# Row maxima of two neighbouring score tiles in one instruction, over two adjacent PSUM banks

### What is the reference?

```python
x = x + 0.5 * _L0_ffn_ref(_layernorm(x), Wq, Wk, Wv, Wo, Wff)
x = x + _L0_attn_ref(_layernorm(x), ...)
x = x + 0.5 * _L0_ffn_ref(_layernorm(x), Wq, Wk, Wv, Wo, Wff)
...

def _L0_ffn_ref(x, Wq, Wk, Wv, Wo, Wff):          # 16 heads of 8
    q, k, v = split_heads(x @ Wq), split_heads(x @ Wk), split_heads(x @ Wv)
    scores = jnp.einsum('bqd,bkd->bkq', q, k) / jnp.sqrt(D)
    attn = softmax(scores, axis=-1)
    out = jnp.einsum('bkq,bkv->bqv', attn, v)
    z = l2_normalize(merge_heads(out) @ Wo)
    return gelu(l2_normalize(z @ Wff))
```

### What does the change do?

The step `f_max` of an even tile now takes the maxima of that tile and the next one in a single instruction over two adjacent banks (128 x 2 x 512), and waits for both scores; the step of an odd tile does nothing. It also waits until the exponentials that read the two places of the maxima sixteen tiles earlier are done. Ring banks are given out by a new rule: an f score pair gets two neighbours, and where the next bank is the last of the ring, that one is left out. TensorE's order is rewritten so that the two tiles of a pair stand together, with nothing between them that isn't an f score. The orders of the other engines are as before.

```diff
 STAGE1_PE = """
-    f_xT:0 f_q:0 f_k:0 f_v:0 a_weights:0 w4:0.0-2 f_xT:1 f_q:1 f_k:1 f_v:1 f_scores:0.0-14 f_av:0.0-1 f_scores:0.15-21
-    f_av:0.2-3 f_scores:0.22-30 f_av:0.4-5 f_scores:0.31-38 f_av:0.6-7 f_scores:0.39-45 f_av:0.8-9 f_scores:0.46-54
-    f_av:0.10-11 f_scores:0.55-62 f_av:0.12-13 f_scores:0.63 f_scores:1.0-5 f_av:0.14-15 f_scores:1.6-11 wo:0
...
+    f_xT:0 f_q:0 f_k:0 f_v:0 a_weights:0 w4:0.0-2 f_xT:1 f_q:1 f_k:1 f_v:1 f_scores:0.0-15 f_av:0.0-1 f_scores:0.16-21
+    f_av:0.2-3 f_scores:0.22-31 f_av:0.4-5 f_scores:0.32-39 f_av:0.6-7 f_scores:0.40-45 f_av:0.8-9 f_scores:0.46-55
+    f_av:0.10-11 f_scores:0.56-63 f_av:0.12-13 f_scores:1.0-5 f_av:0.14-15 f_scores:1.6-11 wo:0 f_scores:1.12-15
+    f_av:1.0-1 zT:0 f_scores:1.16-19 ff:0 f_scores:1.20-21 f_av:1.2 f_scores:1.22-23 f_av:1.3 f_scores:1.24-31 a_xT:0
...
+    a_scores:1.38-39 a_av:1.9-10 f_scores:2.0-5 a_av:1.11 f_scores:2.6-7 a_av:1.12 uT:1.2 a_av:1.13 f_scores:2.8-9
+    a_av:1.14 f_scores:2.10-11 a_av:1.15 f_scores:2.12-15 f_av:2.0 uT:1.3 f_av:2.1 cT:1 f_scores:2.16-19 a_wo:1
+    f_scores:2.20-21 f_av:2.2-3 f_scores:2.22-29 f_av:2.4-5 f_scores:2.30-37 f_av:2.6 f_xT:3 f_av:2.7 f_scores:2.38-39
+    f_q:3 f_k:3 f_v:3 f_scores:2.40-45 f_av:2.8-9 f_scores:2.46-55 f_av:2.10 f_scores:2.56-57 f_av:2.11
+    f_scores:2.58-63 f_av:2.12-13 f_scores:3.0-7 f_av:2.14 f_scores:3.8-9 f_av:2.15 f_scores:3.10-13 wo:2
+    f_scores:3.14-15 f_av:3.0 zT:2 f_scores:3.16-17 f_av:3.1 ff:2 f_scores:3.18-21 f_av:3.2-3 f_scores:3.22-31
+    f_av:3.4-5 f_scores:3.32-39 f_av:3.6-7 f_scores:3.40-47 f_av:3.8-9 f_scores:3.48-55 f_av:3.10 f_scores:3.56-57
+    f_av:3.11 f_scores:3.58-63 f_av:3.12-15 wo:3 zT:3 ff:3 q_xT:0
 """
...
 def ring_banks():
 
-    banks = {}
+    banks, at = {}, 0
     for step in steps(STAGE1_PE):
-        if step[0] in RING_STEPS:
-            banks[step] = len(banks) % RING
+        name, n, i = step
+        if name not in RING_STEPS or step in banks:
+            continue
+        if name == "f_scores":
+            at += at % RING == RING - 1
+            banks[name, n, i + 1] = (at + 1) % RING
+        banks[step] = at % RING
+        at += 2 if name == "f_scores" else 1
     return banks
...
             def f_maxima(n, r):
 
-                dve.wait_ge(f_sc_pe, 64 * n + r + 1)
-                dve.tensor_reduce(f_negmax[:, r % 16:r % 16 + 1], bank("f_scores", n, r), AX.X, ALU.max,
-                                  negate=True).then_inc(f_max_done, 1)
+                if r % 2 == 1:
+                    return
+                low = banks["f_scores", n, r]
+                dve.wait_ge(f_sc_pe, 64 * n + r + 2)
+                if 64 * n + r >= 16:
+                    dve.wait_ge(f_exp_done, 64 * n + r + 2 - 16)
+                dve.tensor_reduce(f_negmax[:, r % 16:r % 16 + 2], ps_ring[:, low:low + 2, :],
+                                  AX.X, ALU.max, negate=True).then_inc(f_max_done, 2)
```

More of the change, by code:

```diff
@@ L118 @@
 STAGE1_PE = """
-    f_xT:0 f_q:0 f_k:0 f_v:0 a_weights:0 w4:0.0-2 f_xT:1 f_q:1 f_k:1 f_v:1 f_scores:0.0-14 f_av:0.0-1 f_scores:0.15-21
-    f_av:0.2-3 f_scores:0.22-30 f_av:0.4-5 f_scores:0.31-38 f_av:0.6-7 f_scores:0.39-45 f_av:0.8-9 f_scores:0.46-54
-    f_av:0.10-11 f_scores:0.55-62 f_av:0.12-13 f_scores:0.63 f_scores:1.0-5 f_av:0.14-15 f_scores:1.6-11 wo:0
-    f_scores:1.12-15 f_av:1.0-1 zT:0 f_scores:1.16-19 ff:0 f_scores:1.20-21 f_av:1.2 f_scores:1.22-23 f_av:1.3
-    f_scores:1.24-30 a_xT:0 f_av:1.4 f_scores:1.31 a_q:0 a_k:0 f_scores:1.32 f_av:1.5 f_scores:1.33-36 f_av:1.6
@@ L124 @@
[L124 to L143, removed]
@@ L144 @@
-    f_scores:3.58-62 f_av:3.12 f_scores:3.63 f_av:3.13-15 wo:3 zT:3 ff:3 q_xT:0
+    f_xT:0 f_q:0 f_k:0 f_v:0 a_weights:0 w4:0.0-2 f_xT:1 f_q:1 f_k:1 f_v:1 f_scores:0.0-15 f_av:0.0-1 f_scores:0.16-21
+    f_av:0.2-3 f_scores:0.22-31 f_av:0.4-5 f_scores:0.32-39 f_av:0.6-7 f_scores:0.40-45 f_av:0.8-9 f_scores:0.46-55
+    f_av:0.10-11 f_scores:0.56-63 f_av:0.12-13 f_scores:1.0-5 f_av:0.14-15 f_scores:1.6-11 wo:0 f_scores:1.12-15
+    f_av:1.0-1 zT:0 f_scores:1.16-19 ff:0 f_scores:1.20-21 f_av:1.2 f_scores:1.22-23 f_av:1.3 f_scores:1.24-31 a_xT:0
@@ new lines @@
+    f_av:1.4 a_q:0 a_k:0 f_scores:1.32-33 f_av:1.5 f_scores:1.34-37 f_av:1.6 f_scores:1.38-41 f_av:1.7
+    f_scores:1.42-45 f_av:1.8 f_scores:1.46-49 f_av:1.9 f_scores:1.50-57 f_av:1.10 f_scores:1.58-59 f_av:1.11
+    f_scores:1.60-61 a_max:0.0-9 f_scores:1.62-63 a_max:0.10 f_av:1.12 a_max:0.11-14 f_av:1.13 a_max:0.15-17 mT:0.0
+    f_av:1.14-15 a_max:0.18-20 wo:1 a_max:0.21 a_scores:0.0-3 zT:1 ff:1 a_scores:0.4-6 mT:0.1 a_max:0.22
+    a_scores:0.7-9 a_max:0.23-28 a_v:0 a_scores:0.10-13 a_av:0.0 a_scores:0.14-15 a_av:0.1 a_scores:0.16-18 a_av:0.2
@@ new lines @@
+    a_scores:0.19 a_max:0.29-30 a_av:0.3 a_xT:1 a_max:0.31-33 a_q:1 a_max:0.34-35 mT:0.2 a_k:1 a_max:0.36 a_av:0.4
+    a_max:0.37-41 a_av:0.5 a_scores:0.20-23 a_av:0.6 a_scores:0.24 a_av:0.7 a_max:0.42-43 a_scores:0.25-27 a_av:0.8
+    a_scores:0.28-29 mT:0.3 uT:0.0-1 a_v:1 a_av:0.9-11 a_scores:0.30-31 uT:0.2 a_scores:0.32-39 a_av:0.12 a_max:1.0-7
+    a_av:0.13 a_max:1.8-12 a_av:0.14 a_max:1.13-14 a_av:0.15 a_max:1.15-17 mT:1.0 a_max:1.18-21 uT:0.3 a_max:1.22-24
+    cT:0 a_max:1.25 mT:1.1 a_max:1.26-28 a_wo:0 a_scores:1.0-8 a_max:1.29-30 a_av:1.0 a_scores:1.9 a_max:1.31-33
@@ new lines @@
+    f_xT:2 a_max:1.34 a_scores:1.10-11 f_q:2 f_k:2 mT:1.2 a_scores:1.12-15 a_av:1.1 a_scores:1.16 a_max:1.35
+    a_scores:1.17-18 a_max:1.36-37 a_av:1.2 a_max:1.38-40 a_av:1.3 a_max:1.41-43 uT:1.0 a_scores:1.19-21 a_av:1.4
+    a_scores:1.22-25 mT:1.3 a_scores:1.26-28 a_av:1.5 a_scores:1.29 a_av:1.6-7 f_v:2 uT:1.1 a_scores:1.30-37 a_av:1.8
+    a_scores:1.38-39 a_av:1.9-10 f_scores:2.0-5 a_av:1.11 f_scores:2.6-7 a_av:1.12 uT:1.2 a_av:1.13 f_scores:2.8-9
+    a_av:1.14 f_scores:2.10-11 a_av:1.15 f_scores:2.12-15 f_av:2.0 uT:1.3 f_av:2.1 cT:1 f_scores:2.16-19 a_wo:1
```

### Where does the old version spend its time?

How to read it: one execution, slowest core, us unless ns; L and a number is a source line. 1 busy time by engine, 2 the same in 40 slices (tenths; PEclk the granted TensorE clock), 3 DMA queues, 4 the chain that set the end, 5 groups by cost and what they waited for, 6 DMA issues and landing times. The chain is left out here.

```text
span 514.3 us, 6835 instructions; the slowest of 8 cores (509.9 to 514.3 us)
## 1 busy us (share of the span) xinstructions
PE 372.1 (72%) x2023; PEld 165.0 (32%) x2023; DVE 413.7 (80%) x928; ACT 310.8 (60%) x797; POOL 176.0 (34%) x244
## 2 busy tenths in 40 slices
PE   2338878868799978899978788735475646587576
PEld 1222222311145444443322222123355113265345
DVE  4989899979898829965999999876986699745983
ACT  1108999888839660689989989933233423342242
POOL 7812000112015431353012010033544689813553
PEclk9757999969899999999999999985597555688778
DMA  4445410002410233034104500000100000000001
GB/s 114 103 116 161 140 46 1 2 1 82 140 46 4 75 84 112 3 84 134 52 0 106 163 1 1 2 0 16 46 2 1 0 0 0 0 3 0 0 1 41
DMA packets 18158, 24.19 MB, mean 47 GB/s; under 512 B 3751, under 2 KB 15402, under 8 KB 17258
## 3 DMA queue, kind: packets, MB, share of 16 engines
q1 hardware_dynamic: 18122, 23.76, 16.7%
HBM read 16.74 MB, written 6.82 MB: 46 GB/s over the span
## 5 line engine op out<-in xcount | busy, mean ns | idle before, releaser
L603 ACT ACTIVATE exps<-ring,f_negmax 128x512 f32<-128x512 f32 x256 | 173.0, 784 | 15.3 <-DVE f_negmax L792 14.0
L792 DVE TENSOR_REDUCE f_negmax<-ring 128x1 f32<-128x512 f32 x256 | 157.0, 676 | 15.4 <-PE ring L988 15.2
L988 PE MATMUL ring<-qs,ks 125*128 125x512 bf16 x256 | 85.8, 399 | 29.5 <-ACT exps L603 26.9
L603 ACT ACTIVATION_READ_ACCUMULATOR exps<-ring,f_negmax 128x1 f32 x256 | 77.9, 304 | 0.0
L999 PE MATMUL f_av<-exps,f_vs 128*32 128x512 f32 x512 | 67.5, 624 | 5.7 <-POOL f_vs L524 5.7
L524 POOL TENSOR_TENSOR f_vs<-f_v,f_inv 128x64 f32<-128x64 f32 x32 | 9.4, 294 | 141.8 <-DVE f_inv L799 141.8
L988 PEld LDWEIGHTS ring<-qs,ks 125*128 125x128 bf16 x256 | 21.7, 97 | 109.2 <-ACT exps L603 96.3
L878 DVE TENSOR_REDUCE a_mx<-ring 128x1 f32<-128x384 f32 (+3 forms) x88 | 50.0, 630 | 7.2 <-PE ring L1017 7.0
L1015 PE MATMUL ring<-ks,qs 125*128 125x128 bf16 (+3 forms) x128 | 29.5, 312 | 3.5 <-DMA qs<-scratch_q 1.9
L1636 ACT ACTIVATE s_hm<-s_hm,s_minus_magic 128x352 f32<-128x352 f32 x16 | 9.4, 589 | 27.1 <-DVE s_hm L1766 26.9
L1943 PE MATMUL s_hT<-ident,s_hq 128*128 128x128 f32 (+1 forms) x48 | 11.2, 359 | 16.1 <-ACT s_hqT L1645 8.7
(11 more groups left out here) (248 smaller groups left out, 751.2 us busy)
## 6 DMA issues: line engine op xcount, KB each, us to landing
ks<-scratch_k SPq DMA_DIRECT2D x36, 96.0 KB
qs<-scratch_q SPq DMA_DIRECT2D x36, 96.0 KB
ks<-scratch_k SPq DMA_DIRECT2D x18, 192.0 KB
qs<-scratch_q SPq DMA_DIRECT2D x18, 192.0 KB
scratch_k<-parts_k SPq DMA_DIRECT2D x6, 384.0 KB, 3.7
scratch_q<-parts_q SPq DMA_DIRECT2D x6, 384.0 KB, 5.2
scratch_q<-parts_q SPq DMA_DIRECT2D x6, 256.0 KB, 5.2
x<-in_L_attn_x SPq DMA_DIRECT2D x2, 256.0 KB, 3.9
```

The lines of the kernel that those rows point to most:

```text
L603: act.activation(pt[q % NBUF][:, j, i * SEQ:(i + 1) * SEQ], bank("f_scores", n, r), ACT.Exp, bias=f_negmax[:, r % 16:r % 16 + 1], accum_ou ...
L792: dve.tensor_reduce(f_negmax[:, r % 16:r % 16 + 1], bank("f_scores", n, r), AX.X, ALU.max, negate=True).then_inc(f_max_done, 1)
L988: pe.matmul(dst, ks[b][0:MROW, h, kb * P:(kb + 1) * P], qs[b][0:MROW, h, :], start=True, stop=True).then_inc(f_sc_pe, 1)
```

### How fast was the old version?

| | before |
|---|---|
| time, median of 3 runs | 515.1 us (513.82 to 522.53) |
| profiled execution, its own time | 516.32 us |
| its span, slowest core | 514.3 us (cores: 509.9 to 514.3) |
| PE (TensorE matmul) busy | 372.1 us (72%) |
| DVE (VectorE) busy | 413.7 us (80%) |
| ACT (ScalarE) busy | 310.8 us (60%) |
| POOL (GpSimd) busy | 176.0 us (34%) |
| f row maxima on DVE | 256 instructions, 157.0 us busy |
| f exponentials on ACT | 256 instructions, 173.0 us busy, and 77.9 us for reading their sums |

### What happened to the run time?

Change in run time: +3.8%.

The changed kernel takes 536.5 us (median of 4 runs, 534.4 to 543.2) against 515.1 us before, 21.4 us more. The ratio is 1.0375 (95% interval 1.0325 to 1.0424), which is 17 to 22 us: it is slower. In the profiled execution (534.4 us) the slowest core spans 532.4 us, the cores 527.2 to 532.4. The median of the eight core spans rose by 17.4 us, from 512.0 to 529.4 us.

A forecast was written before the change was run, and what follows sets the result against it. The prediction took ScalarE to bound the f score stretches, and added 8.5 us at double value products and 1.5 us at pass starts, less 2 us saved: +8 us, so 523 us, range 514 to 531.

The forecast's parts named there:

- the late hand-over: Behind double value products, a pair's maxima come at about 85.55 us, ScalarE wants them at 85.08: about 0.5 us standstill.
- the sum of 8 us: Whole kernel: +8.5 us at double value products, +1.5 us at pass starts, -2 us from merged reductions.
- ScalarE is the bound where f scores run: In two f score stretches ScalarE is busy 57.39 of 60 and 61.86 of 70 us, VectorE 55.12 and 62.55.
- A merged instruction saves 0.07 us, 9 us of VectorE in all, and 2 us of it reach the end: On VectorE's row maxima, 128 of 256 reductions go, each pair at about 1.15 us; 2 us credited to the total.
- most of ScalarE's idle time was taken not to be a wait for maxima: In the two f score stretches ScalarE idles 2.6 and 8.1 us, most of it claimed not spent waiting for maxima.
- 509: Strongest not-slower case, in us: VectorE truly paces, its saved 9 us pass through, refills stay hidden; no chance of its own.
- Refilling after a double value product costs 0.5 us, 17 times, 8.5 us: Behind TensorE's 1.92 us double products with f scores following, ScalarE waits for the pair's maxima and never regains it.
- Starting the four passes costs 1.5 us; single products stay hidden: Starting the four score passes adds 1.5 us in all; 0.96 us single value products should just add no wait.
- The new order was given no cost of its own: TensorE's rewritten order has no term in the sum; it enters only through its 17 double products followed by f scores.
- The bank rule, which the sum did not name: Giving ring banks out in neighbouring pairs has no term in the sum.

### Why was the prediction wrong?

The prediction was 523 us with a range of 514 to 531; the kernel takes 536.5 us. It had the direction right, and the mechanism of the late hand-over; the sum of 8 us was short by 13.4 us.

**The main cause.** The exponentials on ScalarE pace these passes (undisturbed they start 0.66 us apart), and the change hands row maxima to it later and in pairs. A pair's instruction waits for both scores and releases both tiles only at its end. With the same order and banks, but single reductions that each wait for their own score, the kernel was 9.4 us slower than before (524.1 us). Two single reductions that wait for both scores and release a tile each made it 13.1 us (527.8 us), and with one common release 20.0 us (535.0 us), all but the full loss of 21.4 us, without any merged instruction. So the hand-over costs 10.6 us, and the larger part of it, 6.9 us, is the common release: moving only that raised ScalarE's wait for maxima from 14.8 to 26.9 us (mean of the cores). Waiting for the second score is the smaller part, 3.7 us, and less on cores of like clock (last section). The other 9.4 us come from the new order of TensorE's program that the pairs bring with them (7.6 us with the order alone, 522.3 us) and the banks (1.8 us, not clear of the scatter). The merged instruction itself gains nothing that can be measured.

**"ScalarE is the bound where f scores run": held, as far as the waits show.** Its wait for maxima rose from 14.0 to 27.3 us, while its work stayed the same, and the 18.4 us by which the last f tile is late came out at the end as 17.4 us of span.

**"A merged instruction saves 0.07 us, 9 us of VectorE in all, and 2 us of it reach the end": too high.** VectorE's time for the maxima fell from 157.0 to 151.2 us, 0.045 us a pair. Of that nothing reached the end: two single reductions with a common release cost 20.0 us, the merged one 21.4 us. One reading behind it was wrong as well: most of ScalarE's idle time was taken not to be a wait for maxima, but in the stretch from 50 to 110 us all of its 2.6 us were (in the second stretch 1.8 of 8.1). And 9 us saved in full would have given 506 us, not 509.

**"Refilling after a double value product costs 0.5 us, 17 times, 8.5 us": right mechanism, size too large.** The order has 16 such products. Cutting them in two gave back 5.7 us by the times and 3.7 us by the start of the last f tile, 0.2 to 0.4 us each. At the product that the prediction was read from, at the same place of the changed kernel, the loss was 0.14 us: two scores were not slow to come, but ScalarE still had tiles in hand, since one more tile had been written ahead of the product.

**"Starting the four passes costs 1.5 us; single products stay hidden": too low.** In the first pass the start costs 0.5 us. The whole hand-over was forecast at 10 us and measured at 10.6, but that is luck: less of it lies at the double products and 5 to 7 us lie elsewhere, against 1.5. Part of that is where f scores are mixed with steps of the masked attention and a pair meets gaps that a single tile passed through. Ahead of tile 2.8, where ScalarE did not wait before, it waited 0.69 us on the cores with full clock and 2.25 us where TensorE's clock was low. In the second pass it waited twice for more than a microsecond in the stretch shown here (the changed kernel), the second time behind a single product of eight matmuls, which takes 1.93 us at a granted clock of 0.50 (in the kernel before, such products took 1.07 us at full clock):

```profile
127.61 1.93 PE L1009 MATMUL f_av<-exps,f_vs 128*32 128x512 f32 x8
127.78 1.23 DVE L802 TENSOR_REDUCE f_negmax<-ring 128x2 f32<-128x1024 f32 x1 [0.29 <-PE ring L998]
129.03 0.69 ACT L608 ACTIVATE exps<-ring,f_negmax 128x512 f32<-128x512 f32 x1 [1.19 <-DVE f_negmax L802]
...
130.60 2.35 DVE L802 TENSOR_REDUCE f_negmax<-ring 128x2 f32<-128x1024 f32 x2 [1.60 <-PE ring L998]
...
131.86 0.69 ACT L608 ACTIVATE exps<-ring,f_negmax 128x512 f32<-128x512 f32 x1 [1.38 <-DVE f_negmax L802]
```

The first wait ends 0.02 us after the end of the pair's 1.23 us instruction (127.78 + 1.23 = 129.01). The Trainium skill, page "Perfetto Trace Analysis", section on DVE / Act engine instructions, says that the engine pushes its semaphore update at the end of an instruction, when all its bytes are written; these rows agree with it.

**The new order was given no cost of its own: the step that failed most.** The sum counted instructions and hand-overs, and took the reordering as free. With the banks it cost 9.4 us, of the 13.4 us that the sum was short (3.4 us more lie in the merged instruction, put at 2 us saved and measured at 1.4 us lost, and 0.6 in the hand-over). Alone it cost 7.6 us. It lies in the steady stretches as well as among the attention's steps: with the order alone the last f tile is 6.8 us late, of which 1.0 us is there at the end of the first pass, 2.1 come where f work and attention mix and 3.7 behind that. Every single move is of one kind, the second score of a pair goes ahead of steps that it stood behind, and so leaves them as a longer gap without scores. By which moves the time is lost was not isolated, and part of it is where TensorE's clock was low (last section).

**The bank rule, which the sum did not name, is small.** It leaves out 7 banks among 485 uses; with it the order took 524.1 us, without it 522.3, and the starts of the last f tile overlap.

### What carries over to other kernels?

Before merging two instructions of an engine that is not the bound, price the hand-over rather than the overhead. The first half now comes later by the wait for the second input plus the length of the second half (here 0.6 us), against 0.045 us saved, and if the engine behind is the bound, each place without that much lead is a loss. Of the two, the late release cost more here (6.9 against 3.7 us), so where one instruction must serve two consumers, ask first whether the first of them can be let go early. A reordering that a merge needs is a change of its own, to be measured alone. And a difference between two kernels in one stretch is not yet the price of what changed there: compare the cores of one execution too, as their clock can differ in that stretch.

### What was not expected of the hardware?

TensorE's granted clock was low (0.5, its 1.2 GHz level) for a longer time just where a value product stands. The slowest core of the kernel before (bounds, length, busy PE, PEld, DVE, ACT, POOL, then the clock):

```profile
49.00:53.00 4.00, 4.00 (x22) 1.03 (x22) 2.61 (x5) 3.79 (x12) 0.14 (x1) 0.76 0.17 49
53.00:56.00 3.00, 2.01 (x16) 0.51 (x17) 3.00 (x7) 2.87 (x9) 0.29 (x1) 1.00 0.49 134
```

and of the changed one:

```profile
49.00:53.00 4.00, 3.53 (x13) 0.82 (x16) 3.54 (x5) 4.00 (x13) 0.29 (x1) 0.51 0.13 36
53.00:56.00 3.00, 3.00 (x17) 0.42 (x7) 0.33 (x1) 2.37 (x8) 0.00 (x0) 0.52 0.47 130
```

There the double product takes 3.64 us (the one at this place 2.69 us in the kernel before, others at full clock 1.92), and the wait behind it is the longest of the first pass (timeline of the changed kernel):

```profile
51.93 3.64 PE L1009 MATMUL f_av<-exps,f_vs 128*32 128x512 f32 x16
...
56.38 1.23 DVE L802 TENSOR_REDUCE f_negmax<-ring 128x2 f32<-128x1024 f32 x1 [3.05 <-PE ring L998]
...
57.64 0.69 ACT L608 ACTIVATE exps<-ring,f_negmax 128x512 f32<-128x512 f32 x1 [2.28 <-DVE f_negmax L802]
```

The same was seen with the new order alone and single reductions: on seven of the eight cores the clock was low around 80 us, where it had been full before, a product took 3.48 us, and ScalarE waited:

```profile
78.46 3.48 PE L998 MATMUL f_av<-exps,f_vs 128*32 128x512 f32 x16
...
83.02 0.69 ACT L602 ACTIVATE exps<-ring,f_negmax 128x512 f32<-128x512 f32 x1 [1.00 <-DVE f_negmax L791]
```

So part of what an order costs or gains is where the low stretches fall. The cores of one execution run the same program, so they show the price:

- With the order alone, the first pass (start of tile 0.0 to 1.0) took 45.5 to 45.7 us on those seven cores and 43.4 us on the eighth, against 43.1 to 44.2 us before.
- In the changed kernel, tiles 2.0 to 2.16 took 16.2 us on the four cores with a low stretch there and 14.6 us on the four others.

The mean clock over the whole kernel hides this (0.85 to 0.87 in both). Counted from the granted clock in slices of 1 us, the median core of the kernel before has 20.5 us at the low level during its f work (tiles 0.0 to 1.63 and 2.0 to 3.63) and 14.4 us between the last f tile and 362 us; the changed kernel has 32.4 us and none. The f work of cores with equal low time:

| | low time, us | f work, us |
|---|---|---|
| before | 20.5 | 198.2, 198.6, 199.1 |
| order and banks | 20.5 | 204.6, 205.8 |
| one release, two reductions | 20.5 | 214.2 |
| changed | 20.5 | 213.5 |
| before | 23.9 | 200.2, 200.3, 200.5 |
| order alone | 23.9 | 205.0 |
| order and banks | 23.9 | 205.8, 206.6 |
| wait for both, a release each | 23.9 | 206.6, 206.9 |

At equal low time the changed kernel is 14.9 us slower in its f work, against 17.2 us by the medians of all cores: some 2 us of the loss go with the clock, and the order alone keeps 4.7 us. Order and banks and the one release lie 9.0 us apart (205.2 and 214.2), while the wait for both scores with a release for each tile adds 0.5 us to order and banks. These are few cores of one execution each. Whether the change itself moves the low stretches into the f work stays open; with the same order the low stretch at 80 us was there on seven cores, and with the banks as well on four.
